# VectorE's chain of a chunk in steps 1 to 4 of an eight-step turn, two products for each addition

**Profile.** The page is one execution under the profiler, slowest core; times in us unless marked ns, Lnnn a source line. Parts: engine busy times, 40 slices in busy tenths (PEclk is TensorE's granted clock), DMA queues, the critical chain, the costliest instruction groups (busy, mean ns, idle before and its releaser), DMA issues. The chain is left out here.

```text
span 6184.1 us, 128246 instructions
## 1 busy us (share of the span) xinstructions
PE 4007.3 (65%) x33555; PEld 3027.3 (49%) x33556; DVE 3990.5 (65%) x13566; ACT 2299.6 (37%) x4845; POOL 3334.4 (54%) x3285
## 2 busy tenths in 40 slices
PE   6733333333333333396797219988898898889997
PEld 2411111111111112396797117777777777777886
DVE  1568888888888886687685335555555555555444
ACT  2144444443333332000001115555555555555554
POOL 0477777777777776100000577766767777667000
PEclk6556666666766666698897559999999999999998
DMA  6277666666666664487593346655655555555332
GB/s 231 76 263 240 224 224 224 225 224 227 227 227 227 227 227 143 182 335 296 236 376 114 131 151 193 197 184 190 197 192 195 195 190 190 189 195 172 94 89 70
DMA packets 547642, 1235.07 MB, mean 200 GB/s; under 512 B 203028, under 2 KB 243853, under 8 KB 510078
## 3 DMA queue, kind: packets, MB, share of 16 engines
q1 hardware_dynamic: 258268, 621.42, 30.0%
q10 hardware_dynamic: 160290, 406.74, 17.5%
q0 software_dynamic: 128608, 202.58, 10.5%
HBM read 617.24 MB, written 626.78 MB: 201 GB/s over the span
## 5 line engine op out<-in xcount | busy, mean ns | idle before, releaser
L1545 POOL DMA_INDIRECT slots<-wide_buf,key_flat x1568 | 1579.9, 1008 | 666.6 <-issue 609.3
L586 POOL DMA_INDIRECT wide_buf<-rel_table,get_rows x1568 | 1632.0, 1041 | 553.7 <-issue 532.5
L842 PE MATMUL PS<-xt 128*128 128x392 bf16 x2496 | 721.8, 410 | 1248.6 <-DVE xt L818 1214.4
L842 PEld LDWEIGHTS PS<-xt 128*128 128x128 bf16 x2496 | 202.4, 109 | 1677.1 <-DVE xt L818 1544.2
L818 DVE TENSOR_SCALAR xt<-lane,key_rel 128x392 bf16<-128x392 f16 x2496 | 815.1, 327 | 0.0
L1076 PE MATMUL PS<-xt,wide_buf 128*128 128x192 bf16 x7203 | 599.7, 247 | 192.9 <-DVE xt L1105 192.1
L1729 PE MATMUL PS<-xt 128*128 128x128 f32 x4024 | 615.6, 299 | 125.5 <-DVE cross L1615 124.6
L1076 PEld LDWEIGHTS PS<-xt,wide_buf 128*128 128x128 bf16 x7203 | 599.1, 142 | 193.6 <-DVE xt L1105 192.7
L866 ACT CAST node<-PS 128x392 bf16<-128x392 f32 x832 | 385.4, 480 | 723.8 <-PE PS L842 712.7
L1599 DVE TENSOR_TENSOR xt<-key_flat,xt 128x512 f32<-128x512 bf16 x503 | 346.9, 690 | 463.0 <-PE PS L1729 462.8
L1581 DVE SCALAR_TENSOR_TENSOR wide_buf<-wide_buf,same 128x128 f32<-128x128 f32 x1567 | 549.4, 351 | 145.8 <-issue 140.7
(11 more groups left out here) (269 smaller groups left out, 5349.8 us busy)
## 6 DMA issues: line engine op xcount, KB each, us to landing
wide_buf<-counts SPq DMA_DIRECT2D x147, 1568.0 KB, 8.6
slots<-zeros ACTq DMA_DIRECT2D x28, 6656.0 KB
xt<-slots SPq DMA_DIRECT2D x503, 364.0 KB
q_starts<-zeros ACTq DMA_DIRECT2D x28, 3584.0 KB
wide_buf<-q_starts SPq DMA_DIRECT2D x56, 1792.0 KB
counts<-node ACTq DMA_DIRECT2D x52, 1568.0 KB, 5.7
sums<-wide_buf SPq DMA_DIRECT2D x28, 1792.0 KB
rel_table<-wide_buf ACTq DMA_DIRECT2D x49, 512.0 KB, 2.6
```

Of the source, the lines that this page charges most:

```text
L586: nc.gpsimd.indirect_dma_start(G[u][:, k, :], None, table, rows(get_rows[:, u, k:k + 1]))\
L842: ins = nc.tensor.matmul(PS[b][:, 0:WC], place_hot[b][:, j, :], key_hot[b][:, j, :], start=j == 0, stop=j == WJ - 1)
L1545: nc.gpsimd.indirect_dma_start(slots, rows(put_at[:, u, k:k + 1]), RB[u][:, k, :], None)\
```

**Old kernel.**

| | before |
|---|---|
| time, median of three (lowest, highest) | 6179.6 us (6175.47, 6185.02) |
| the profiled execution: its time, its span | 6185.83 us, 6184.1 us |
| mean granted clock of TensorE | 0.792 |
| TensorE matmul busy, whole span | 4007.3 us (65%) |
| VectorE busy | 3990.5 us (65%) |
| ScalarE busy | 2299.6 us (37%) |
| GpSimd busy | 3334.4 us (54%) |

**Reference program.**

```python
row, col = src, dst
edge_input = concatenate([x[row], x[col], edge_attr, edge_weight / 5.0], axis=-1)   # 64 + 64 + 16 + 1
h = silu(edge_input @ ew1 + eb1)          # 128
m_ij = silu(h @ ew2 + eb2)                # 128
agg = segment_sum(m_ij, row, num_segments=6250)
upd = silu(concatenate([x, agg], -1) @ nw1 + nb1) @ nw2 + nb2
x = layernorm(x + (x + upd))
```

**Modification.** In a turn the 28 operations of the next chunk's chain stood in steps 0 to 6, one ahead of each of the four additions of a step. Now they stand in steps 1 to 4: in steps 1 to 3 one ahead of and one behind each addition, eight a step, and in step 4 one behind each. The six operations of `addresses`, and the wait for the scatters ahead of them, move from the start of step 0 into step 1, behind the copy of the lanes and the loading of the bins. `remainder` (steps 1 and 3) keeps its place; the first now comes ahead of `addresses` in step 1. The other engines' programs are the same.

```diff
--- before.py
+++ after.py
@@ -1615,7 +1615,7 @@
                         nc.vector.tensor_tensor(agg[:, ds(at, P)], agg[:, ds(at, P)], AP[k % 2][:, tile_cols(j)], ALU.add)\
                             .then_inc(added, 1)
 
-                    CHAIN = CE // GR
+                    assert CE % (2 * GR) == GR
                     ADD_LAG = 6
 
                     def block_slots(m, first, count=BLOCK, last=False, i=None, c=None, v=None):
@@ -1626,8 +1626,6 @@
                             return m is not None and (k >= 0 or not first) and not (last and k >= REST)
                         at = ()
                         for s in range(count):
-                            if c is not None and s == 0:
-                                addresses(i, c, v)
                             if c is not None and s in (1, 3):
                                 remainder(c, v, s // 2)
                             if there(s - 1):
@@ -1635,11 +1633,17 @@
                             k = s - ADD_LAG
                             if there(k) and k % 2 == 0:
                                 at = bins(m, k, 2 if there(k + 1) else 1)
+                            if c is not None and s == 1:
+                                addresses(i, c, v)
                             for j in range(GR):
-                                if c is not None and s < CHAIN:
-                                    extend(i, c, v, s * GR + j)
+                                if c is not None and 1 <= s < 1 + CE // (2 * GR):
+                                    extend(i, c, v, (s - 1) * 2 * GR + 2 * j)
                                 if there(k):
                                     add(m, k, first and k < 2, j, at[k % 2 * GR + j])
+                                if c is not None and 1 <= s < 1 + CE // (2 * GR):
+                                    extend(i, c, v, (s - 1) * 2 * GR + 2 * j + 1)
+                                elif c is not None and s == 1 + CE // (2 * GR):
+                                    extend(i, c, v, (s - 1) * 2 * GR + j)
                                 if j == 1 and there(s - 3):
                                     hot(m, s - 3, first and s - 3 < 2)
```

**Effect.** New time over old: 1.0066, so slower.

The changed kernel took 6217.09 us (median of four, 6203.31 to 6230.47) against 6177.53 us (6173.18 to 6185.02) for the kernel before: a ratio of 1.0066, 95% interval 1.0054 to 1.0078. It is slower by about 40 us, where the forecast was 125 us faster. The profiled execution spans 6201.6 us and is the shortest of the four, while the profiled one of before took 8 us more than its median; so the two profiles differ by 17.5 us and not by 40, and they explain no more than that.

What follows compares the result with a forecast made beforehand. GpSimd at 36.5 us a turn plus about 0.5, TensorE's floor 36.0 and 1 to 1.5 of waits gave a turn of about 37.6 us; 2.5 less over 51 turns, 127, cut to 125: 6055 us, between 6005 and 6130.

Steps and rivals of the forecast that it cites:

- The landing as the one cause of TensorE's 4 idle us a turn: TensorE's waits, 2.6 us a turn for VectorE's additions and 1.4 for slots, both come from GpSimd's late start and late landing.
- The additions of step 0: VectorE, step 0: its additions no longer stand behind the wait for the scatters' landing; no separate size given.
- The price of the crowded steps: VectorE, steps 1 to 3: eight products instead of four, plus addresses in step 1, cost 1 to 1.5 us a turn.
- GpSimd nearly back to back: Chain ends 20 to 23 us after the landing, before GpSimd is free; GpSimd takes 36.5 us a turn plus about 0.5.
- TensorE's floor of 36.0 us: TensorE's busy time per turn, 36.0 us, taken as the least a turn can take.
- The turn of 37.6 us: Forecast length of a turn after the change, 2.5 us less than 40.1, over 51 turns.
- The way to the other side that was named: Crowded steps hold TensorE's additions 5 us a turn, over the 4 saved; near 6230 us; slower by over 0.2%: 0.05.

**Why the prediction was wrong.**

The forecast was 125 us faster; the kernel became about 40 us slower (6217.09 against 6177.53 us).

**The main cause.** Two subtractions of VectorE, in steps 1 and 3, wait for casts of ScalarE, and the additions that TensorE needs stand behind them. In the new order VectorE stands at the start of step 1 until ScalarE has made its first cast of the chunk, 3.65 us in the turn looked at, and behind that wait come the address operations, eight products and the additions. From the subtraction to the step's last addition this took 5.9 us, where a step of TensorE takes 4.2, so the time stood was not made up. That is so in every second turn; in the others a pause at the head of VectorE's loop holds it instead, ahead of the same heavy step, and only the second subtraction stands. TensorE's waits for the additions doubled, from 2.64 to 5.25 us a turn, and ate all that the change had won. With the two subtractions put behind the additions of their steps, and nothing else touched, the changed kernel took 6107.65 us instead of 6217.09, and those waits fell to 1.06 us. The same edit took only 22 us from the kernel before (6151.42 against 6173.64), where each step had four products.

Neither the wait nor the crowd does it alone. Before the change the second subtraction stood 108.3 us in 1600, with four products behind it (3.2 us of work in the turn looked at), and TensorE's waits in that step were 23.1 us. After the change it stood 64.6 us with eight products behind it (4.5 us of work), and TensorE's waits there were 52.1 us. VectorE can make up for a wait or for a crowd, and not for both in one step.

**The landing as the one cause of TensorE's 4 idle us a turn.** Half right. With the chain shorter (21.0 us from its addresses to its end in one turn, 32.7 before), TensorE's wait for the slots went from 1.41 us a turn to none, and VectorE's wait for the landing from 61.2 us in 1600 to none. The other part, the waits for additions, was not the landing's alone: in every second turn VectorE pauses about 5 us at the head of its loop (last section), and TensorE waited 4.75 us behind one such pause. The additions of step 0 did get free of the landing, as the forecast said, but not of the pause: after the change TensorE still waited 37.3 us in 1600 in step 0.

**The price of the crowded steps, 1 to 1.5 us a turn: this step failed.** The sum had it as all that was left of the waits for additions, and they measured 5.25 us. As the price of the crowd it was about right: 1.06 us a turn with the subtractions out of the way. But the subtractions' wait for ScalarE's casts was in the profile of before (137.1 us in 1600), and it got no term. An earlier landing does not bring the first cast forward: in the program the cast waits for the landing too, but ScalarE spent no time in that wait in this stretch, before or after, and made the cast when its own order came to it, beside TensorE's step 0. Before the change the first subtraction mostly came after the cast (28.8 us of standing in 40 turns), as the landing or the pause at the loop's head had held VectorE already; once VectorE came earlier, it stood there 75.6 us, ahead of the heaviest step. Products on half the columns (half of each row left out) took 46 us from the changed kernel and 20 us from the one before, so roughly 26 us of the outcome hang on the length of the crowd.

**GpSimd nearly back to back, at 36.5 us a turn plus 0.5.** It did not come so: it still idled 3.98 us ahead of its chunk in the turn looked at. The chain was done at 4543.05 us, yet GpSimd also needs ScalarE's third cast of the chunk, which ran from 4544.15 us, in ScalarE's step 4 behind the second subtraction. The start that had waited for the chain now waited for a cast, 132.1 us in 1600, and neither TensorE nor VectorE waited for the scatters. Only with the subtractions moved did GpSimd work without a break between chunks, and then it took 38.16 us a turn, and the slots were what TensorE waited for most (2.19 us a turn). The 36.5 us had been read from one turn. In the kernel before, chunks also began without a break in 20 of 40 turns, and every fourth had a gap of some 7 us between two of its scatters:

```profile
4613.57 0.97 POOL L1545 DMA_INDIRECT slots<-wide_buf,key_flat  x1 [0.30 <-issue]
4621.63 0.96 POOL L1545 DMA_INDIRECT slots<-wide_buf,key_flat  x1 [7.09 <-issue]
```

The idle time ahead of the chunks was 2.0 us a turn on average and not 3 to 4, so back to back was worth about 2 us of 40.1, which is what the moved subtractions brought to a turn (38.16 us), and the kernel took 6107.65 us with them, not the 6055 of the forecast.

**TensorE's floor of 36.0 us.** It was no floor: it held steps at a lower granted clock behind long waits. TensorE was busy 35.06 us a turn after the change, and 34.92 us with the subtractions moved, at a mean granted clock of 0.97. The turn of 37.6 us in the forecast also lies a little above both of its sums, 36.5 + 0.5 and 36.0 + 1 to 1.5.

**The way to the other side that was named**, waits for additions of 5 us a turn, is what came, at 5.25 us; it had been put down to crowding alone and priced near 6230 us, and given a chance of 0.05. The two halves of the change bear the same account. The shift by a step with four products a step made 6240.23 us: the chain then ended in step 7, SyncE loads the slots only behind the chain, and they were late by 3.78 us a turn. The pairs of products from step 0, without the shift, made 6179.75 us, no difference to before, with the landing in time and 4.10 us of waits for additions.

What stays open: how much each of the two subtractions would give if moved alone, as both were moved together (TensorE's waits after the change were 104.9 us in step 1 and 52.1 in step 3), and how much of the waits in step 1 hangs on the pause at the loop's head. In the turns with the pause VectorE hardly stands at the first cast (2.6 us in 20 turns, 73.0 us in the other 20), and TensorE waits for additions as long (105.4 and 103.2 us). With the subtractions moved, TensorE stood for slots while VectorE paused, which hides the pause there.

**What to carry to other kernels.**

When work is packed closer on an engine that runs in order, list every wait that stands in the packed stretch, also those of operations that the diff only shows as context, and ask for each what stands behind it. A wait that costs little ahead of a light step can cost most of its length ahead of a heavy one; put the operation that waits behind those that others need. And where the wait of the critical engine goes away, look at what the released engine's start needs besides: here GpSimd's start came to hang on the last cast instead of the last product. And read a rate from many turns, as one turn can leave out gaps that come every second or fourth.

**What the hardware showed that was not expected.**

**A pause at the head of VectorE's loop.** Its loop makes two turns a pass, and once a pass, at the first instruction of the pass, VectorE is idle for some time with no releaser in the profile: 4 to 6 us before and after the change, 2.7 us with the step shifted and four products a step. Before the change this is the address operation, after it the copy of the lanes, so it goes with the place and not with the operation (20 times in 40 turns, 94.6 us in 1600). One of each, with TensorE's wait behind the one of before:

```profile
4545.07 0.18 DVE L1561 TENSOR_SCALAR key_flat<-row_idx 128x28 int32 x1 [5.45 <-issue]
...
4550.32 2.06 PE L1729 MATMUL PS<-xt 128*128 128x128 f32 x8 [4.75 <-DVE cross L1615]
```

```profile
4558.92 0.17 DVE L1593 COPY xt<-xt 128x4 f32<-128x4 f32 x1 [4.41 <-issue]
```

The pause goes with a fetch of instructions. The profile has a DMA queue of the kind "instruction". In the 4.41 us of the pause shown of the changed kernel (4554.51 to 4558.92) it moved one packet:

```profile
q14 instruction: 1, 0.01, 0.4%
```

So it did in each of the 58 pauses in 3900 to 5500 us of three kernels (18 before, 20 after, 20 with the step shifted), and in none of the stretches of the same length 20 and 40 us later. That the packet is VectorE's, and that VectorE waits for it, is inferred; no run changed the length of the loop. The Trainium skill, page "Advanced Engine Details and Errata", section "ISA Cache", gives an engine other than TensorE a cache of 32 KB in two lines of 256 instructions each; by that, a loop body of two turns that does not fit would be fetched again at each pass, and the trace agrees, with a packet in each pause and one pause a pass. The same page's "Control Flow Timing" has about 108 ns for a compare-and-branch, so by it the branch alone does not make a pause of 4.41 us.

**A long wait of TensorE also slows the step after it.** Busy time and granted clock of TensorE after the change: a full step, the wait of 3.6 us, the step after it, and the next:

```profile
4519.50:4523.80 4.30, 4.28 (x41) 1.00 0.59 202
4523.80:4527.40 3.60, 0.00 (x1) 1.00 0.29 103
4527.40:4533.20 5.80, 5.80 (x39) 0.71 0.34 91
4533.20:4537.40 4.20, 4.20 (x42) 1.00 0.53 164
```

The step behind the wait took 5.8 us at a mean granted clock of 0.71, between the levels of 1.2 and 2.4 GHz, where a step at 1.00 takes 4.2: a wait of 3.6 us costs 5.2. The wait of 1.86 us at 4539.42 left the next step at its 4.2 us (4543.61 was its next L1733). The Trainium skill, page "TensorE: Matmul & The Clock Gate", section "What's actually happening", says that the throttled state is the default and activity releases it; the trace agrees, with 0.71 behind the long wait and 1.00 a step later.

**Dependent products back to back.** Two products of the chain one behind the other take 0.85 us together, as the rows with x2 show, so the second starts 0.50 us after the first; with an addition between them the engine is never idle: product to addition is 0.27 us and addition to product 0.23. A pair without an addition between its products so leaves VectorE idle for some 0.15 us (0.50 less the 0.35 of one product), twice in each of the steps 1 to 3. After the change:

```profile
4526.06 0.28 DVE L1615 TENSOR_TENSOR cross<-cross,PS 128x128 f32 x1
4526.29 0.85 DVE L1581 SCALAR_TENSOR_TENSOR wide_buf<-wide_buf,same 128x128 f32<-128x128 f32 x2
4527.06 0.28 DVE L1615 TENSOR_TENSOR cross<-cross,PS 128x128 f32 x1
```
